# A gated cross-attention and ternary feed-forward block: x split and transposed off TensorE, token sums in f16 halves

**Profiler page.** The page is one execution under the profiler, slowest core; times in us unless marked ns, Lnnn a source line. Parts: engine busy times, 40 slices in busy tenths (PEclk is TensorE's granted clock), DMA queues, the critical chain, the costliest instruction groups (busy, mean ns, idle before and its releaser), DMA issues.

```text
span 843.2 us, 15432 instructions
## 1 busy us (share of the span) xinstructions
PE 810.8 (96%) x5760; PEld 489.8 (58%) x5760; DVE 700.3 (83%) x1178; ACT 414.2 (49%) x675; POOL 232.6 (28%) x184
## 2 busy tenths in 40 slices
PE   4889999999999999989999999999999999999997
PEld 4577777777777777754454454444544544545443
DVE  6799999999999999886968959969779599576765
ACT  1466564444444444345537546555376365453651
POOL 2320006988888810010300303003003021201100
PEclk9999999999999999999999999999999999999999
DMA  8056451111111000000120210300302103012011
GB/s 289 1 201 226 151 174 51 51 50 50 50 50 50 25 0 1 1 2 0 22 30 1 69 32 19 82 1 25 75 1 59 41 1 90 9 37 62 1 38 62
DMA packets 47015, 45.92 MB, mean 54 GB/s; under 512 B 32128, under 2 KB 32640, under 8 KB 46976
## 3 DMA queue, kind: packets, MB, share of 16 engines
q1 hardware_dynamic: 46976, 45.43, 17.4%
HBM read 29.69 MB, written 8.39 MB: 45 GB/s over the span
## 4 chain that ended last, share of the span: by engine, by line
issue 48%; POOL 6%; DVE 0%; POOLq 0%
POOL xs L1062 6%; DVE t L1234 0%; POOL grs L1071 0%; POOLq L1012 0%; DVE t L1258 0%; POOLq L1062 0%; POOL g_rs L1055 0%; POOL t L1050 0%; POOLq L1073 0%; POOL t L1045 0%; POOLq L1060 0%; DVE gr L1238 0%; POOLq L1070 0%; POOL t L1048 0%; POOLq L562 0%
## 5 line engine op out<-in xcount | busy, mean ns | idle before, releaser
L1098 PE MATMUL R<-wt,gw 128*128 128x512 f16 x1024 | 236.7, 379 | 0.0
L1168 ACT ACTIVATE gf<-Z 128x512 f32<-128x512 f32 x128 | 75.7, 592 | 200.4 <-PE Z L1087 200.4
L1098 PEld LDWEIGHTS R<-wt,gw 128*128 128x128 f16 x1024 | 100.1, 98 | 119.5 <-issue 0.8
L1203 DVE SCALAR_TENSOR_TENSOR gw<-gf,wsc,gw 128x512 f16<-128x512 f32 x128 | 101.5, 793 | 59.2 <-ACT gw L1174 59.2
L1087 PE MATMUL Z<-g_xt,wt 128*128 128x512 f16 x512 | 117.9, 379 | 1.1 <-PEq L562 1.1
L1087 PE MATMUL Z<-g_xt_odd,wt 128*128 128x512 f16 x512 | 117.7, 379 | 0.0
L681 PE MATMUL psum<-wo,ot 128*128 128x512 f16 x384 | 88.2, 379 | 6.6 <-DVE ot L852 6.6
L1174 ACT ACTIVATE gw<-gf,wsc 128x512 f16<-128x512 f32 x128 | 92.4, 722 | 4.4
L196 PE MATMUL psum<-xt,wq 128*128 128x256 f16 x768 | 91.4, 273 | 1.2 <-DVE pr L952 1.1
L1087 PEld LDWEIGHTS Z<-g_xt,wt 128*128 128x128 f16 x512 | 50.0, 98 | 61.9 <-issue 2.0
L1087 PEld LDWEIGHTS Z<-g_xt_odd,wt 128*128 128x128 f16 x512 | 50.1, 98 | 60.4
(11 more groups left out here) (139 smaller groups left out, 1109.4 us busy)
## 6 DMA issues: line engine op xcount, KB each, us to landing
xs<-x SPq DMA_DIRECT2D x16, 512.0 KB, 5.6
wt<-w_ffn SPq DMA_DIRECT2D x8, 1024.0 KB, 5.3
wc<-w_ffn SPq DMA_DIRECT2D x16, 512.0 KB, 3.3
out<-ob SPq DMA_DIRECT2D x28, 256.0 KB, 2.1
wt<-wk_t SPq DMA_DIRECT2D x1, 1024.0 KB, 7.6
wt<-wq_t SPq DMA_DIRECT2D x1, 1024.0 KB, 9.8
wt<-wv_t SPq DMA_DIRECT2D x1, 1024.0 KB, 12.8
wt<-wo_t SPq DMA_DIRECT2D x1, 1024.0 KB, 13.9
```

The lines of the kernel that those rows point to most:

```text
L1098: last = mm(R[tt][:, :], gw[:, a, h, tt * P:(tt + 1) * P], wpr[:, h, :], start=(h == 0 and a == 0), stop=(h == HB - 1 and a == 1))
L1168: a_.activation(gf[:, h % GR], Z[h % NZ][:, :], ACT.Gelu, scale=1.0 / X_SCALE).then_inc(gelu_done, 1)
L1203: v.scalar_tensor_tensor(gw[:, 1, h, :], gf[:, h % GR], wsc[:, h:h + 1], gw[:, 0, h, :], ALU.mult, ALU.subtract).then_inc(gw_ready, 1)
```

**Old kernel.**

| | before |
|---|---|
| median of 3 runs | 844.1 us (843.77 to 844.2) |
| the profiled execution | 844.9 us, span 843.2 us |
| TensorE busy | 810.8 us (96%) |
| VectorE busy | 700.3 us (83%) |
| ScalarE busy | 414.2 us (49%) |
| GpSimd busy | 232.6 us (28%); 83.55 us of the stretch 200 to 300 us |
| mean granted TensorE clock | 0.994 |
| a 128x512 f16 transpose by queue in the feed-forward part, issue to landing | 2.5 us |

**Computes.**

```python
def cross_attention(query, kv_source):        # 16 heads of 32, 77 context rows
    q = (query @ w_q.T).reshape(B, T_q, 16, 32)
    k = (kv_source @ w_k.T).reshape(B, T_kv, 16, 32)
    v = (kv_source @ w_v.T).reshape(B, T_kv, 16, 32)
    attn = softmax(einsum('bqhd,bkhd->bhqk', q, k) * 32 ** -0.5)
    out = einsum('bhqk,bkhd->bqhd', attn, v).reshape(B, T_q, 512)
    return out @ w_o.T

def ffn(x):                                   # 512 -> 2048 -> 512
    h = gelu(x @ absmean(W_fc).T)             # absmean: weights in -1, 0, 1
    h = layernorm(h) * ln_w + ln_b
    return h @ absmean(W_proj).T

x = x + tanh(g_xattn) * cross_attention(layernorm(x), ctx)   # x: 2 x 2048 x 512
x = x + tanh(g_ffn) * ffn(layernorm(x))
```

**Change tried.** In attention, VectorE still takes the statistics of x, but ScalarE applies them (a scale and a shift) and writes both the float32 value and its f16 high half, GpSimd computes the shift and the low half, and SyncE's queue transposes both halves into the layout that TensorE reads, for pairs 2 to 15. TensorE's transposes, ScalarE's and VectorE's reads of their results, and VectorE's scaling go. In the feed-forward part, the sums over the tiles' features are split into f16 halves by ScalarE and VectorE before TensorE adds them over the partitions, and this stands after the fifteenth of the sixteen down steps, not after the thirteenth. SyncE's loads are put in a new order to make room for the transposes.

```diff
+            if for_act:
+                nc.vector.tensor_scalar(less_mean[:], mv[:, :, 0], -1.0, None, ALU.mult)
...
-            def project_q(i, half, to, blocks=(0, 1)):
-                nc.tensor.wait_ge(xt_ready, 2 * i + 2)
+            def project_q(i, half, to, blocks=(0, 1), turned=False):
+                if turned:
+                    for s in range(2):
+                        nc.tensor.wait_ge(ax_turned[s], 16 * i - 16)
+                else:
+                    nc.tensor.wait_ge(xt_ready, 2 * i + 2)
...
+            def scale_x_on_act(i):
+
+                nc.scalar.wait_ge(shift_ready, i - AHEAD + 1)
+                nc.scalar.wait_ge(ax_lo, 2 * i - 4)
+                for s in range(2):
+                    nc.scalar.wait_ge(ax_turned[s], 16 * i - 32)
+                for s in range(2):
+                    tile = xs[:, ds(i, 1), s, :].rearrange("p a n -> p (a n)")
+                    nc.scalar.activation(xn[:, s, :], tile, ACT.Identity, bias=shift[:, s:s + 1], scale=rs[:, s:s + 1])
+                    nc.scalar.activation(axh[:, s, 0, :], tile, ACT.Identity, bias=shift[:, s:s + 1],
+                                         scale=rs[:, s:s + 1]).then_inc(ax_hi, 1)
...
+                        def turn_x(i, s):
+
+                            sp.wait_ge(ax_lo, 2 * (i - 2) + s + 1)
+                            sp.wait_ge(q_prod, 2 * i)
+                            sp.dma_start_transpose(xt[:, :, :, s * P:(s + 1) * P].rearrange("p a k n -> p (a k) n"),
+                                                   axh[:, s].rearrange("p a n -> p (a n)")).then_inc(ax_turned[s], 16)
...
+                        for i in range(NP):
+                            if i + 4 < NP:
+                                sp.wait_ge(x_in, 16 * i + 32)
+                                load_x(i + 4)
+                            if i + 2 < NP:
+                                turn_x(i + 2, 0)
+                                turn_x(i + 2, 1)
+                            if i < PW - 1:
+                                load_sum(2 * i + 2)
+                                load_sum(2 * i + 3)
+                            if PW <= i < PW + NCHUNK // 2 - 1:
+                                load_chunk(2 * (i - PW) + 2)
+                                load_chunk(2 * (i - PW) + 3)
...
+                            pool.wait_ge(ax_hi, 2 * i - 4)
                             g.tensor_tensor(rs[:], ve[:], neg_half[:, 0:2], ALU.pow).then_inc(rs_ready, 1)
+                            pool.wait_ge(rs_ready, i + 1)
+                            g.tensor_tensor(shift[:], less_mean[:], rs[:], ALU.mult).then_inc(shift_ready, 1)
+
+                        def x_low(i):
+                            for s in range(2):
+                                pool.wait_ge(ax_hi, 2 * i - 4 + s + 1)
+                                g.tensor_tensor(axh[:, s, 1, :], xn[:, s, :], axh[:, s, 0, :], ALU.subtract).then_inc(ax_lo, 1)
...
                         with pool.Fori(0, NCHUNK // 2) as m:
-                            rstd(m + PW + 3)
                             ternarize(m, 0)
                             ternarize(m, 1)
+                            x_low(m + PW + 3)
+                            rstd(m + PW + 4)
...
-                            if x_ahead or not q_ahead:
-                                if x_ahead:
-                                    transpose_x(i + 2, 0, V1)
-                                else:
-                                    transpose_group(2, V1)
+                            if not q_ahead:
+                                transpose_group(2, V1)
                                 pe.wait_ge(pt_ready, 3 * (2 * i + 1) + 1)
-                                if x_ahead:
-                                    transpose_x(i + 2, 1, T1)
-                                else:
-                                    transpose_group(3, T1)
+                                transpose_group(3, T1)
...
-                            if x_ahead:
-                                x_high(i + 2, 0, V1)
-                                x_high(i + 2, 1, T1)
...
+                            if norm_ahead:
+                                scale_x_on_act(i + AHEAD)
...
                                 dve.wait_ge(x_in, 16 * i + 32)
-                                norm_x(i + 3)
+                                if not first:
+                                    dve.wait_ge(shift_ready, i)
+                                norm_x(i + AHEAD, for_act=True)
...
-                            if x_ahead:
-                                x_low(i + 2, 0, V1)
-                                x_low(i + 2, 1, T1)
...
-                            if norm_ahead:
-                                scale_x(i + 3)
...
+            s12_half = t1[:, 2:4, :].bitcast(f16).rearrange("p a (k n) -> p a k n", k=2)
...
-                        pe.wait_ge(s1_done, HB * g + HB)
-                        pe.wait_ge(s2_done, HB * g + HB)
+                        pe.wait_ge(sums_lo, 2 * g + 2)
...
-                                last = mm(SB[:, k * GT + tt:k * GT + tt + 1], s12[:, k, tt * P:(tt + 1) * P], ones[:, 0:1],
-                                          start=True, stop=True)
+                                for a in range(2):
+                                    last = mm(SB[:, k * GT + tt:k * GT + tt + 1], s12_half[:, a, k, tt * P:(tt + 1) * P], ones_h[:],
+                                              start=(a == 0), stop=(a == 1))
...
-                            if n == 12:
+                            if n == 14:
...
+                    def sum_high(g, k, first):
+
+                        act.wait_ge((s1_done, s2_done)[k], HB * g + HB)
+                        if k == 0 and not first:
+                            act.wait_ge(st_prod, g)
+                        a_.mul(s12_half[:, 0, k, :], s12[:, k, :], S_SCALE[k]).then_inc(sums_hi, 1)
...
+                        sum_high(g, 0, first)
+                        sum_high(g, 1, first)
...
+                    def sum_low(g, k):
+                        dve.wait_ge(sums_hi, 2 * g + k + 1)
+                        v.scalar_tensor_tensor(s12_half[:, 1, k, :], s12[:, k, :], S_SCALE[k], s12_half[:, 0, k, :],
+                                               ALU.mult, ALU.subtract).then_inc(sums_lo, 1)
+
                     def moments(g):
 
+                        sum_low(g, 0)
+                        sum_low(g, 1)
```

More of the change, by code:

```diff
@@ L33 @@
 NG = 2 * NP // GT
+AHEAD = 3
 LN_EPS = 1e-5
@@ L41 @@
 G_SCALE = 2.0 ** 6
+S_SCALE = (2.0 ** 2, 2.0 ** -7)
 QKV_ORDER = ((0, 0), (0, 1), (1, 0))
@@ L98, in build @@
         rs = sb(keep, "rs", [P, 2])
+        less_mean = sb(keep, "less_mean", [P, 2])
+        shift = sb(keep, "shift", [P, 2])
         NT = 2 * NP
@@ L107, in build @@
         g_rs = sb(keep, "g_rs", [P, GT])
-        aseq, ve_ready, rs_ready, xn_ready = (sem("a_" + n) for n in ("ln_seq", "ve_ready", "rs_ready", "xn_ready"))
+        aseq, ve_ready, rs_ready, xn_ready, shift_ready = (sem("a_" + n) for n in (
+            "ln_seq", "ve_ready", "rs_ready", "xn_ready", "shift_ready"))
         s_x1 = sem("x1_loaded")
@@ L112, in build, with norm_x @@
             "ln_seq", "ve_ready", "rs_ready", "xn_ready", "xt_product", "xt_hi", "xt_ready"))
-        def norm_x(i):
+        def norm_x(i, for_act=False):
             for s in range(2):
@@ L156, in build @@
         neg_half = sb(keep, "neg_half", [P, 8])
+        ones_h = sb(keep, "ones_h", [P, 1], f16)
         att = ExitStack()
@@ L165, in build @@
             q = sb(att, "q", [P, 2, DB, 2 * P], f16)
+            axh = sb(att, "axh", [P, 2, 2, D], f16)
             esc = sb(att, "esc", [P, 1])
@@ L176, in build @@
                 "x_in", "xt_product", "xt_hi", "xt_ready", "q_product", "q_hi", "q_ready", "scores_product"))
+            ax_hi, ax_lo = sem("a_x_hi"), sem("a_x_lo")
+            ax_turned = [sem("a_x_turned0"), sem("a_x_turned1")]
             wraw = wt[:].rearrange("p k n -> p (k n)").bitcast(f32).rearrange("p (w k n) -> p w k n", w=4, k=DB)
@@ L298, in _ @@
                         g.memset(neg_half[:], -0.5)
+                        g.memset(ones_h[:], 1.0)
                         g.memset(vs[:], 0.0).then_inc(vs_zero, 1)
@@ L565, in load_x @@
                         def load_x(i):
-                            sp.dma_start(xs[:, ds(i, 1)], x_v[:, ds(i, 1)]).then_inc(x_in, 16)
+                            sp.dma_start(xs[:, i:i + 1], x_v[:, i:i + 1]).then_inc(x_in, 16)
                         def load_sum(c):
@@ L571, in load_sum, with load_chunk @@
                             sp.dma_start(wf[:, c % 2], w_ffn[2 * c:2 * c + 2].rearrange("c p n -> p c n")).then_inc(wf_in[c % 2], 16)
-                        def load_chunk(c, k):
-                            sp.dma_start(wc[k][:], w_ffn[ds(c, 1)].rearrange("c p n -> p (c n)")).then_inc(w_in[k], 16)
+                        def load_chunk(c):
+                            if c >= 2:
+                                sp.wait_ge(w_done, c - 1)
```

(64 more changed lines are left out.)

**Effect.**

| | before | after |
|---|---|---|
| median | 843.93 us | 835.3 us (835.11 to 835.82) |
| ratio | | 0.99, 95% interval 0.9883 to 0.9917 |
| the profiled execution | 844.9 us, span 843.2 us | 835.36 us, span 833.7 us |
| TensorE busy | 810.8 us | 791.0 us |
| mean granted TensorE clock | 0.994 | 0.991 |

The kernel is 8.6 us faster. The predicted time was 828 us, with a range of 820 to 837 us. TensorE's busy time fell by 19.8 us and the span of the profiled execution by 9.5 us: more than half of the work taken off came back as waiting.

What follows compares the result with a forecast made beforehand. TensorE, busy for 96% of the span, was taken as the bound. Attention's 12.2 + 5 - 8 = 9 us and feed-forward's net 6 us made 15 to 16 us together: 828 us, range 820 to 837 us.

Steps and rivals of the forecast that it cites:

- attention's half: Attention, 14 pairs: 12.2 us from transposes plus 5 us of an old wait, less 8 us for a new one: 9 us.
- Feed-forward: Feed-forward part: cheaper token sums save 8 us over seven groups, a later end costs about 2 us; net 6 us.
- The token sums: Feed-forward groups: 1.7 us on TensorE falls to about 0.6 us, saving 1.1 us in each of seven groups.
- The later place of the sums: Last feed-forward group: sums come two steps of 1.7 us later, so VectorE's closing run begins about 2 us later.
- The transposes: Attention: eight transposes of x hold TensorE for 0.87 us a pair; removing them saves 12.2 us over 14 pairs.
- a new wait: Before the weighing of v: TensorE waits 0.57 us a pair for two of VectorE's splits, giving 8 us back.
- The wait at the output projection: Attention: 6.6 us of TensorE waiting should mostly vanish as VectorE loses two scalings and two splits a pair; 5 us taken.
- GpSimd: Attention: some 4 us more work per pair, about a pair's length in its 84% busy stage; little expected to show.
- Late transposed x: Query projection: x queued behind GpSimd's split and weight loads; 1.6 us wait in 14 pairs costs 22 us, ending at 850.

**Why the prediction was right in direction and too large in size.**

The change took 8.6 us off (843.93 to 835.3 us), where 16 us were forecast; 835.3 lies inside the range of 820 to 837. **The gain is nearly all in the feed-forward part: that half alone takes 6.2 us off (837.52 us), and attention's half alone 1.2 us (842.48 us), where 9 us were forecast. Attention's half brings so little because the x transposes ran on TensorE inside a wait for VectorE (six of the eight left out: 844.0 us, nothing gained), and because a new small operation of VectorE is held up by GpSimd (moved away: 830.25 us, 5 us gained).** The hit is in part luck: the feed-forward half alone, 837.52 us, would have lain just outside the range, and the range was wide enough to take an error of 8 us in attention.

*Feed-forward, forecast 6 us net.* The mechanism and the size were right. The token sums, now in f16 halves, were priced at 0.6 us by the pace of other small matmuls and took 0.41 us, so each of seven groups gained 1.30 us and not 1.1. The later place of the sums cost 2.3 us, where 2 us were forecast. The net is 6.8 us in the traces. The 16 instructions of the old sums, in float32, took 1.7 us with weight loads of 192 ns each; the 16 in f16 took 0.41 us with loads of 96 ns. The Trainium skill, in "TensorE: Matmul & The Clock Gate", section "Weight-path perf modes", says that the fast weight load applies to 128 weights that are not FP32; the trace agrees with that direction.

*The transposes, forecast 12.2 us less 8 us for a new wait.* This is the step that failed first. The prediction saw that the weighing of v behind the transposes needs two of VectorE's three splits, but took the three, 1.62 us together, as evenly spaced by 0.54 us, and so let the second end 1.08 us after the first begins. They aren't even: the third is half as wide (128x256, 415 ns), the first two take 686 ns each and begin 0.61 us apart, and the second ends at 1.29 us. So the weighing began 1.34 us after the splits' start with six of the eight transposes left out, against 1.37 with all eight: the transposes had ended within 0.03 us of the floor. The new wait was thus 0.84 us a pair by the prediction's own way of reading, not 0.57, and what the transposes bring is 12.2 - 11.8 = 0.4 us and not 4. Measured, the run with six of eight transposes gone took 844.0 us, ratio 1.0002. Four pairs ahead of the stage in which GpSimd makes the ternary weights took 80.64 us before the change and 80.62 after. The trace of the kernel before held the answer: in the last but one pair, which has no such transposes, TensorE waited 0.69 us at this place. That the splits are this wait was shown from the other side: cutting them to 64 columns in the changed kernel moved the weighing to 0.77 us after their start, and the pair fell from 20.12 to 19.67 us.

*The wait at the output projection, forecast 5 us back.* It did go, from 6.6 to 1.4 us, as VectorE no longer scales x, which took 1.3 us a tile beside GpSimd and 0.54 us without it. But the pairs of the ternary stage gained only 0.2 us each, 21.17 to 20.99, and not the 0.88 us of the wait. This is the second failed step: the prediction counted VectorE's new negated mean as nothing. By its size it is nothing, 0.17 us alone, but beside GpSimd's subtraction it took 1.80 us, and everything behind it on VectorE, up to the next splits, came later; a wait of 0.56 us ahead of the first tile's weighing is the trace's sign of it. The hold also locks the two engines: the pair took on the round of GpSimd, 20.99 us, in which GpSimd was busy for 96% of the time, and when the splits were shortened the hold only grew to 2.29 us. With that operation and its neighbour moved to GpSimd, the pair fell to 20.12 us and the kernel to 830.25 us, 5 us below the changed kernel; the four pairs ahead of the stage kept their 80.62 us, so the two operations cost nothing by themselves. The Trainium skill says in "SBUF — State Buffer", section "Who interferes with whom", that GpSimd and a VectorE operation that uses both ports share a port pair, held for a whole instruction, that `tensor_scalar` can be such an operation when its operands meet certain conditions, and that the side that comes second blocks. The trace agrees: the held operation ended with GpSimd's, at 1.80 us and at 2.29 us. That the port is what it waited for is the page's reading; the runs show the hold and what it costs, not the port.

*GpSimd, forecast to get 4 us more work per pair and to catch up without showing.* It got about 2.5 us (busy 83.55 us of 100 before, 95.98 after, with pairs of 21.17 and 20.99 us). TensorE indeed never waited for its results, even when two more small operations made its round 21.70 us; there only SyncE's queue and ScalarE waited, within the slack of the pair. What showed was its effect on VectorE.

*Late transposed x, forecast as the way to 850 us.* It did not come about. The transposes by queue landed 3.1 to 5.2 us after issue and TensorE waited nowhere for them.

Pair by pair, the nine pairs from the ternary stage on, 187.51 us before and 185.99 after, show how the 1.5 us of attention split. Before, one pair took 20.22 us, six took 21.17 and two 20.13. After, three took 20.12, one 20.69 and five 20.99. So the new hold set in about one and a half pairs later than the old slow scaling of x, lasted one pair longer, and cost 0.2 us less in each.

Left open: the change's own 8.6 us is 1.2 us more than the two halves alone add up to, which is within their intervals, and the profiled execution of the changed kernel also began 1.2 us sooner than the old one's through a shorter wait for the first weights.

**What to carry to other kernels.**

Before counting the work removed from the busiest engine, look at what the instruction behind it needs, and when that is ready: if a chain on another engine ends at the same moment, the work was filler and is worth nothing, however busy the engine looks. Leaving part of that work out in the old kernel is a cheap test that says so before anything is moved, and an iteration near the end of the loop that lacks the work by itself may say it at no cost. Split a row that merges several instructions (x3) by shape before dividing its time by their number. And a tiny VectorE operation is not free while GpSimd works: price it by the GpSimd instruction it may land on.

**What the runs showed of the hardware.**

- A VectorE `tensor_scalar` on 128x2 elements took 0.17 us alone, 1.80 us when it began 0.6 us into a GpSimd subtraction of 128x1024 float32, and 2.29 us when it began 0.1 us into one. The statistics' aggregation on 128x6 elements, just ahead, took 0.15 us under the same GpSimd instruction.
- VectorE and GpSimd, meeting in this way once a pair, locked: the slower one's round, 20.99 us, became the pair's, and work taken from VectorE, worth 0.45 us a pair elsewhere, vanished into a longer hold.
- Sixteen f16 matmuls of 128x128 weights and one column, with their loads, held TensorE for 0.41 us; eight float32 ones, recorded as sixteen, for 1.7 us.
- A queue transpose of 128x1024 f16 landed 3.2 us after issue (median of 28), against 2.5 us for one of 128x512.
